# A third place for block outputs with closer blocks and own fetch times at the end, and image 0's statistics ahead of the folding of weights

## The diff under test

It has two parts. The first gives `rows_out` a third place, lets the last two groups' blocks be spread over 72 and 60 slots instead of 84, and gives the fetches of images 11 to 15 slots of their own; some slots of `PE_SLOT`, `ACT_SLOT`, `DVE_SLOT` and the offsets of `xt` and `gelu` move by a quarter to two slots. The second takes image 0's statistics and root out of VectorE's walk and puts them ahead of the folding of the other weights, with only the gate's fold ahead of the root; PE's last two small products of the folding move behind image 0's eight products, to a slot ahead of `KT`.

```diff
-OUT_BUFS = 2
+OUT_BUFS = 3
...
-ACT_SLOT = {"x_tok0": 1.75, "x_tok1": 3.25, "qkv": 15.75, "exp_q": 34, "exp_k": 34.75, "q_ch0": 41, "ctx_t": 42,
+ACT_SLOT = {"x_tok0": 1.25, "x_tok1": 3.25, "qkv": 15.75, "exp_q": 34, "exp_k": 34.75, "q_ch0": 41, "ctx_t": 42,
...
-            "logits": 67.5, "scores": 72.75, "xf0": 78, "xf1": 79.75, "pick": 82.5, "place": 86.25, "table": 88.75}
+            "logits": 67.5, "scores": 72.75, "xf0": 78, "xf1": 79.75, "pick": 82.5, "place": 86, "table": 87.75}
...
+LAST_SPANS = (72, 60)
+SPAN = tuple(PERIOD * size for size in GROUPS[:-len(LAST_SPANS)]) + LAST_SPANS
+LAST_FETCH = {11: 111, 12: 133, 13: 159, 14: 180, 15: 200}
...
-XT, GELU, TAKE_Y = 1, 1.5, 1.75
+XT, GELU, TAKE_Y = 1.75, 1.75, 1.75
...
-    return ready if g == 0 else max(ready, start_slot(g - 1) + PERIOD * GROUPS[g - 1])
+    return ready if g == 0 else max(ready, start_slot(g - 1) + SPAN[g - 1])
...
-    return start_slot(g) + int(4 * PERIOD * GROUPS[g] * (q - BLOCK0[g]) / BLOCKS[g]) / 4
+    return start_slot(g) + int(4 * SPAN[g] * (q - BLOCK0[g]) / BLOCKS[g]) / 4
...
 def fetch_slot(n):
 
+    if n in LAST_FETCH:
+        return START[BATCH - 1] + LAST_FETCH[n]
     g = group_of(n)
-    done = start_slot(g) + PERIOD * GROUPS[g] + FETCH_AFTER
+    done = start_slot(g) + SPAN[g] + FETCH_AFTER
...
+            def fold_gate():
+
+                dve.wait_ge(s_load_small, 16 * 8)
+                dve.wait_ge(s_wtr, 2)
+                then(dve.scalar_tensor_tensor(out=gate_c[:, :], in0=h_ps[:, 1, 2 * P:WIDE + P], scalar=-1.0 / CH,
+                                              in1=gate_w_sb[:, :], op0=ALU.mult, op1=ALU.add), s_fold, 1)
+                dve.tensor_copy(wqkv_t[:, 0:EXPERTS], gate_c[:, :]).then_inc(s_wqkv, 1)
...
+            for h in range(2):
+                input_stats(0, h)
+            dve.wait_ge(s_wtr, 1)
+            dve.tensor_copy(wqkv_t[:, Q_COL:QKV], h_ps[:, 0, 0:3 * P]).then_inc(s_wqkv, 1)
+            dve.wait_ge(s_st1, 1)
+            stats1(0)
+            fold_gate()
+            root_first()
+            fold_weights()
             for g in ticks():
...
+            def fold_gate_out():
                 pe.wait_ge(s_fold, 3)
                 pe.wait_ge(s_wready, 4)
...
             for g in ticks():
                 if g == at(0, PE_SLOT["Q0"] - 1):
                     prepare_weights()
+                if g == at(0, PE_SLOT["KT"] - 1):
+                    fold_gate_out()
```

## What the kernel has to compute

```python
x = x + conv(ln_c(x), W_qkv, W_out, b_out, g_norm, g_out)   # attention, per image
t = to_tokens(x)                                            # 16 x 1024 tokens of 128
t = t + ffn(ln_t(t), gate_w, gate_b, W1, b1, W2, b2)        # experts
...
logits = xf @ gate_w + gate_b
probs = softmax(logits)
top2_vals, top2_idx = top_k(probs, 2)
for e in range(8):                                          # hidden size 256
    h = gelu(xf @ W1[e] + b1[e])
    out += cw[:, e] * (h @ W2[e] + b2[e])                   # cw: top2_vals, else 0
```

## Baseline

| | |
|---|---|
| median of 3 runs | 840.89 us (838.65 to 841.69) |
| profiled execution | 844.55 us, its span 842.7 us |
| PE busy | 645.8 us (77%) |
| VectorE busy | 590.6 us (70%) |
| ScalarE busy | 518.2 us (61%) |
| GpSimd busy | 516.1 us (61%) |
| mean granted clock of TensorE | 0.909 of full speed |

### One profiled run, no edit

How to read it: one execution, slowest core, us unless ns; L and a number is a source line. 1 busy time by engine, 2 the same in 40 slices (tenths; PEclk the granted TensorE clock), 3 DMA queues, 4 the chain that set the end, 5 groups by cost and what they waited for, 6 DMA issues and landing times.

```text
span 842.7 us, 15573 instructions
## 1 busy us (share of the span) xinstructions
PE 645.8 (77%) x3979; PEld 537.8 (64%) x3979; DVE 590.6 (70%) x2185; ACT 518.2 (61%) x1382; POOL 516.1 (61%) x536
## 2 busy tenths in 40 slices
PE   4647546879998989898989898889888867778511
PEld 2425415767877787778777877787767656667400
DVE  4588996886889788978897989797978652222211
ACT  1433325666768696859695869587858563556532
POOL 1004464352177777777777777777777777776274
PEclk9877777999999999989999999899989989999855
DMA  6500035757687888787777787877777778889421
GB/s 167 143 25 29 26 122 158 218 170 230 196 248 226 269 247 258 221 264 248 244 243 250 252 246 249 254 234 240 244 247 235 237 226 283 258 250 305 138 78 56
DMA packets 120864, 173.45 MB, mean 206 GB/s; under 512 B 20792, under 2 KB 82888, under 8 KB 120776
## 3 DMA queue, kind: packets, MB, share of 16 engines
q1 hardware_dynamic: 103352, 138.65, 53.0%
q0 software_dynamic: 16384, 33.59, 13.5%
q10 hardware_dynamic: 1040, 0.21, 0.1%
HBM read 112.86 MB, written 62.14 MB: 208 GB/s over the span
## 4 chain that ended last, share of the span: by engine, by line
PE 37%; DVE 23%; issue 11%; POOL 11%; ACT 9%; DMA 4%; SPq 3%; POOLq 0%; DVEq 0%; ACTq 0%
PE y_ps L1117 10%; PE ab L1040 9%; PE h_ps L1107 8%; POOL y_rows L499 7%; POOL rows_in L485 3%; PE ab L1052 3%; DMA xb<-rows_in 3%; PE ab L1027 3%; PE t_ps L1098 2%; DVE yb L991 2%; ACT L544 2%; ACT y_rows L581 2%; PE ab L1074 2%; ACT qkv L548 1%; DMA y_rows<-rows_out,row_back 1%
## 5 line engine op out<-in xcount | busy, mean ns | idle before, releaser
L485 POOL DMA_INDIRECT rows_in<-xf_tok,row_of x256 | 258.2, 1008 | 219.9 <-DVE row_of L936 141.8
L499 POOL DMA_INDIRECT y_rows<-rows_out,row_back x256 | 255.6, 998 | 96.7 <-issue 77.2
L1117 PE MATMUL y_ps<-wb,hid 128*128 128x128 f32 x1472 | 207.1, 286 | 48.4 <-DVE yb L991 41.4
L1117 PEld LDWEIGHTS y_ps<-wb,hid 128*128 128x128 f32 x1472 | 193.1, 198 | 78.5 <-ACT hid L594 40.6
L1107 PE MATMUL h_ps<-xt,wb 128*128 128x256 f32 x736 | 200.7, 398 | 0.0
L594 ACT ACTIVATE hid<-h_ps,wb 128x256 f32<-128x256 f32 x368 | 160.0, 476 | 53.6 <-PE h_ps L1107 53.3
L991 DVE TENSOR_TENSOR yb<-y_ps,wb 128x256 f32<-128x256 f32 x184 | 76.9, 418 | 121.9 <-PE y_ps L1117 120.6
L1107 PEld LDWEIGHTS h_ps<-xt,wb 128*128 128x128 f32 x736 | 134.5, 200 | 19.5
L588 ACT ACTIVATE xt<-t_ps 128x256 f32<-128x256 f32 x184 | 71.0, 386 | 106.0 <-PE t_ps L1098 105.3
L1040 PE MATMUL ab<-wqkv_t,x_sb 128*128 128x392 f32 x256 | 107.5, 536 | 20.6 <-DVE gate_f L763 16.1
L581 ACT ACTIVATE y_rows<-y_rows,share 128x128 f32<-128x128 f32 x256 | 88.7, 403 | 34.0 <-DMA y_rows<-rows_out,row_back 34.0
(11 more groups left out here) (174 smaller groups left out, 883.7 us busy)
## 6 DMA issues: line engine op xcount, KB each, us to landing
wb<-experts SPq DMA_DIRECT2D x184, 321.0 KB
xb<-rows_in SPq DMA_DIRECT2D x184, 128.0 KB, 3.5
rows_out<-yb SPq DMA_DIRECT2D x184, 128.0 KB
rows_in<-zeros SPq DMA_DIRECT2D x78, 128.0 KB, 2.3
x_sb<-in_x_dram SPq DMA_DIRECT2D x16, 512.0 KB, 4.9
out_dram<-out_sb SPq DMA_DIRECT2D x32, 256.0 KB, 4.0
rows_in<-xf_tok,row_of POOLq DMA_INDIRECT x256
y_rows<-rows_out,row_back POOLq DMA_INDIRECT x256, 4.0
```

The costliest lines, as they stand in the source:

```text
L485: pool.indirect_dma_start(out=rows_in[group_of(n) % 2], out_offset=bass.IndirectOffsetOnAxis(ap=row_of[:, n % X1_RING, k, t:t + 1], axis=0 ...
L499: pool.indirect_dma_start(out=y_rows[:, r, k, :], out_offset=None, in_=rows_out[p % OUT_BUFS][0:BLOCKS[p] * ROWS, :], in_offset=bass.Indir ...
L1117: last = pe.matmul(y_ps[:, i * P:(i + 1) * P], hid[:, q % 2, k, i * P:(i + 1) * P], wb[:, r, HIDDEN + k * CH:HIDDEN + (k + 1) * CH], start ...
```

## Timing with the edit

Faster: a run takes 0.63% less time than it did.

The changed kernel takes 837.49 us in the median of 15 runs (834.79 to 841.05); the kernel before, over 15 runs beside it, 840.89 (838.65 to 847.21). The ratio is 0.9937 with a 95% interval of 0.9918 to 0.9956, so the gain is 3.4 us by the medians and 5.3 us by the ratio (3.7 to 6.9 by its interval). The forecast was 829, in a range of 822 to 836.

What follows compares the result with a forecast made beforehand. From 227 us on the kernel was taken as one GpSimd queue with one wait of 17.86 us, ahead of it a latency chain. Gains of 2.0 + 1.4 + 8.4 = 11.8 us off the median 840.89 gave 829, range 822 to 836.

Steps and rivals of the forecast that it cites:

- the end: Last group: the fetches of image 14 start at 785 instead of 793.4, a gain of 8.4 us (3.4 to 10.5).
- steady part: Middle of the kernel: GpSimd's pauses ahead of the sends of images 12 and 14 go, 2 x 0.7 = 1.4 us.
- hole: GpSimd's wait of 17.86 us ahead of the fetches of image 14, forecast to shrink to 9 to 11 us.
- Image 0: Start: earlier statistics and root bring gate_x at about 24.6 instead of 26.55, a gain of 2.0 us (0 to 2.9).
- so a shift of image 0 arrives there: Up to image 4's send: a latency chain through VectorE, PE and ScalarE passes on image 0's gain, some 2 us.
- At 283 GB/s 17.9 MB last 63.3 us: Last group: bytes over the best window's rate put the last block at 783.0 and the fetch of image 14 at 785.7.
- SP's stall: Last group's first store: SP waits for image 11's additions until 738.82, which thinned the other windows; the third place removes it.
- from 3.4: Low end of the gain forecast for the last group, 3.4 to 10.5 us.
- the hole closes fully: Rival, 0.10: image 13's additions come faster and GpSimd's wait ahead of image 14's fetches goes, giving 820 us.
- VectorE's order: Last block's addition stands behind both halves of image 13, so image 14's fetches cannot start before about 783.9.
- DMA holds the last group: Rival, 0.18: loads, stores and fetches already fill the DMA engines; last group gains 0 to 3.4 us, time 834 to 838.
- slower: Rival, 0.08: xt behind weightings on ScalarE holds up PE, 1.6 us per image, 17.6 us lost, time 847 us.

Runs made afterwards that it cites:

- head_only: The kernel before with only image 0's statistics and root put ahead of the folding of the other weights: 841.61 us, ratio 0.9997 to before.
- ring_eight_scalar: The changed kernel with eight places for loaded blocks instead of six and the stores of finished halves on ScalarE's queue: 829.85 us, ratio 0.9851 to before.
- ring_eight: The changed kernel with eight places for loaded blocks instead of six: 831.10 us, ratio 0.9868 to before.

## Review

### Why the prediction was wrong

The largest miss is the end: 8.4 us were forecast, and by the traces 3.0 came (4.0 against the first execution of before). Beside it the base was wrong, and the start's gain arrived in part.

**The base.** The sum was 11.8 us, and it was taken off the median. The step that failed is "so 840.89 - 11.8 = 829": the rows came from an execution of 844.55 us, and part of what was priced comes out anew in each execution. The second one, of 840.01, has no pause of 1.04 us ahead of image 12 and none ahead of image 14, so it held nothing of the 1.4 us of the *steady part*; its hole was 16.4 and not 17.9. Whether the change takes such pauses away is not shown, since they come and go with either order. From that execution's span to the changed kernel's it is 838.2 to 835.2, 3.0 us, and the medians say 3.4. The 4.5 us between the spans of two executions of the same kernel are more than half of the 7.5 us between the first pair.

**Image 0.** The term was mis-sized a little (2.0 forecast, 2.4 to 2.85 measured at gate_x, since PE began at 14.94 and not at 15.5; its products took 7.78 us, 7.73 were forecast), and the mechanism up to there was right. What failed is "so a shift of image 0 arrives there": in the changed kernel's execution nothing of it is left at the send of image 4 (223.9 with the new start, 223.5 without), and in the mean of four executions with the same order 1.5 of 2.6 us. The part that is lost up to image 1 goes with the clock, by the nine kernels with this start and by the pair with added products. head_only lost the rest in two more stretches at the lower clock and in a wait for a block's load at 188, which stands in PE's order ahead of image 4's products. So the chain up to image 4 is no row of delays that add up, and what is lost on it differs from one execution to the next.

**The end.** Two steps failed. "At 283 GB/s 17.9 MB last 63.3 us" set bytes over rate: the group took 67.6 us from its first load to its last store (714.79 to 782.44), and with 5.5 MB less it took 65.8 (711.0 to 776.8). Bytes were the wrong quantity. And SP's stall, held to have thinned the other windows, was the only part that counted: its removal alone brings 3.4 us up to the fetch of image 14 (78.5 to 75.1), and the closer blocks, on which the forecast of 785 rested, none. The forecast of 785 was made on the time axis of before, and 3.4 us of earlier sends were to come off it besides; the measured 785.80 has 3.6 us of earlier sends in it and stands for 789.4 on that axis.

The range had a slip of its own. At 254 GB/s the 790 is the time of the last block, like the 783.0 at 283, and the fetch comes 2.7 us behind it; "from 3.4" takes it for the fetch. So the least gain of the end is under 1 us and not 3.4, and by its own sum the range ends at 839 instead of 836. The sum for *the hole closes fully* is 819 and not 820.

VectorE's order, the forecast's floor of 783.9, never came to bear. By its own sum the floor is 779.0 on the changed kernel's axis (the last fetch of image 13 at 769.74, then 6.15, 0.43 and 2.7). The second half of image 13 was added from 780.66 to 782.08, 12.3 us behind that fetch and not 6.15, because ScalarE weighted its last rows only at 779.94, behind the gelu of the last blocks. The last block's addition stands right behind it, as forecast, but PE's products for that block end at 781.81, so the blocks held the half and not the half the block.

The rival named *DMA holds the last group* gave 834 to 838 us and so held the time, but not by its mechanism. The rivals *the hole closes fully* and *slower* did not happen; xt behind the weightings showed no price.

**What holds the end now, and what stays open.** Ring, bytes, the order of the halves, the halves' stores and the plan's loads have each been excluded as the only bound, and in the changed kernel with eight places the last store still comes 67.7 to 70.8 us behind the last send. The traces show two pieces. The first is the run-up to the first block's result, 18.3 us from the last send's end in the changed kernel (710.3 to 728.5) and 15.3 to 18.9 in its versions with eight places or short loads. PE's order puts the turns of five blocks ahead of the first block's second products, and the turns wait for the loads; the first turn and the fifth, in the timeline of PE of the changed kernel:

```profile
717.07 0.44 PE L1115 MATMUL t_ps<-ident,xb 128*128 128x128 f32 x2 [2.14 <-DMA xb<-rows_in]
...
727.20 0.41 PE L1115 MATMUL t_ps<-ident,xb 128*128 128x128 f32 x2
727.45 1.06 PE L1134 MATMUL y_ps<-wb,hid 128*128 128x128 f32 x8
```

The second piece runs from that result to the last store, in the windows of before, of the changed kernel and of ring_eight_scalar:

```profile
734.45:790.71 56.26, 46.03 (x315) 41.38 (x314) 15.08 (x31) 34.92 (x97) 31.10 (x32) 1.00 0.80 252
```

```profile
728.54:782.44 53.90, 45.95 (x315) 39.74 (x314) 16.46 (x33) 36.62 (x104) 32.07 (x34) 1.00 0.86 266
```

```profile
725.96:775.39 49.43, 45.01 (x315) 40.19 (x314) 16.34 (x33) 36.33 (x104) 31.32 (x33) 1.00 0.86 290
```

PE is busy there for 45.0 to 46.0 us in all three, at a clock of 1.00. What the third place and the larger ring take away is PE's idle time: 10.2 us in before, 8.0 in the changed kernel, 4.4 in ring_eight_scalar. So behind the ring the next bound is PE's own work (in ring_eight's window above it is busy for 27.77 of 30 us), and some 4.4 us are all that is left above it in this piece. No run shortened PE's work or changed the order of the run-up, so what these would bring is not shown.

### What to carry to other kernels

Take more than one profiled execution of the kernel before, ask of each wait and each stretch at a lower clock whether it belongs to the kernel or to that execution, and subtract only the first kind from a median. Do the same with the kernel after: other kernels that share its order up to a point are further executions of it up to there. A gain at the head of a latency chain through TensorE need not be passed on one to one: what comes earlier can also move and lengthen the stretches at the lower clock. Where blocks go through a ring, look at the time that a load is under way, the places of the ring and the busy time of the engine behind them before dividing bytes by a bandwidth.

### What the runs showed of the hardware

Two executions of the same kernel differ by 4.5 us of span, and the traces name the places: a block's load that PE waited 1.47 us for in the one and not in the other, a stretch at the lower clock from 214 to 220 in the one alone, and 1.4 us in the hole. With the same order of instructions the granted clock from 26 to 38 us was 0.57 to 0.61 in six executions and 0.72 in three, and image 1 came 1.2 to 1.9 us sooner behind image 0 in those three. Thirteen added products between image 0's and image 1's own kept the clock at 1.00 through 26 to 52 us and brought image 1's gate_x 3.9 us earlier (52.77 to 48.89; 0.4 us of it were there at image 0's). The DMA engines moved 323 GB/s over 30 us when the ring had eight places, more than the best window of before (283), and more than the 308 that the forecast had taken for the most.
